# A graph kernel whose skip rows are projected in the middle from transposed rows kept in place of x, with evictions moved by a slot and the picks' one-hots made by ScalarE

### What does this kernel compute?

```python
h = relu(layernorm(x))
q, k, v, skip = h @ Wq.T + bq, h @ Wk.T + bk, h @ Wv.T + bv, h @ Wskip.T + bskip
rst  = edge_softmax_sum(q[src] . k[dst], v[src], dst)          # 4 heads of 64
g    = sigmoid(concat([skip, rst, skip - rst]) @ Wgate.T + bgate)
rst  = g * skip + (1 - g) * rst
x    = x + prelu(layernorm(rst) * ln_w + ln_b)
h2   = relu(layernorm(x))
neigh = segment_mean(h2[src] * edge_weight, dst)
out  = x + concat([neigh, h2]) @ W.T + b
```

### What does the change do?

Skip rows leave the front. ScalarE copies the turned tile into `xs[:, T, :]` instead of `hT`, where it stays. The second half's columns become 257: k and one column that holds `Wskip.T @ u`, which a new step `turn_gate` of VectorE forms once, ahead of the first tile, together with the constant `bskip . u`. VectorE then adds that constant to one column in place of the two operations on skip rows. SyncE loads the gate's weights ahead of the biases, and `bskip` once more as a row.

At the begin of the middle TensorE makes the skip rows tile by tile in banks 0 to 5 (two matmuls of 256 columns and one of a single row for the bias), and ScalarE copies them over `xs`, group by group ahead of that group's exponential. `fade_rows` of a group now comes behind the exponential of the next. The copies of W1 move behind the first normalised rows. The root of a group is taken a place earlier; evictions by ScalarE are those of groups 0 and 1 alone and stand a group later, VectorE has the rest; TensorE turns group 4 ahead of multiplying group 3.

In the last stage ScalarE builds the picks' one-hots: five squares of (node - src) and one relu of 1 minus that. VectorE only converts the sources, two steps earlier, and SyncE loads them 60 edge tiles ahead into two buffers.

```diff
-        wT = pj("wT", [P, 2, 4 * D])
+        KW = D + 1
+        wT = pj("wT", [P, 2, 2 * D + KW])
@@ scalar, front
-                    A.copy(hT[:, b, :, :].rearrange("p c n -> p (c n)"), bank[b][:, 0:2 * P]).then_inc(hT_ready, 1)
+                    A.copy(xs[:, T, :], bank[b][:, 0:2 * P]).then_inc(hT_ready, 1)
@@ tensor, front
-                    for n, (lo, hi) in enumerate(((0, 2 * D), (2 * D, 4 * D))):
+                    for n, (lo, hi) in enumerate(((0, 2 * D), (2 * D, 2 * D + KW))):
+                        if T == 0 and n == 1:
+                            pe.wait_ge(gate_turned, 1)
@@ vector, front
+                def turn_gate():
+                    dve.wait_ge(gate_in, 16)
+                    f(V.tensor_tensor(gate_u[:, :], gate[:, 0:D], gate[:, 2 * D:3 * D], ALU.add))
+                    dve.wait_ge(weights_copied, 6)
+                    for c in range(2):
+                        last = V.scalar_tensor_tensor(dot[:, c, :], wskT[:, c, :], 1.0, gate_u[:, :], ALU.mult, ALU.mult,
+                                                      accum_out=wT[:, c, 3 * D:3 * D + 1])
+                    last.then_inc(gate_turned, 1)
...
-                    V.tensor_tensor(xs[:, T, :], bank[3 + 2 * b][:, D:2 * D], bias[:, 3 * D:4 * D], ALU.add).then_inc(proj_read, 1)
-                    if T >= 1:
-                        dot_skip(T - 1)
+                    V.tensor_scalar(zs[:, T:T + 1], bank[3 + 2 * b][:, D:D + 1], skip_off[:, 0:1], None, ALU.add).then_inc(proj_read, 1)
@@ middle
-        BY_DVE = FIRST[LAST - 1]
+        BY_DVE = FIRST[LAST - 2]
@@ scalar, middle
                 for g, (lo, hi) in enumerate(GROUPS):
+                    for T in range(lo, hi):
+                        act.wait_ge(skip_done, T + 1)
+                        A.copy(xs[:, T, :], bank[T % 6][:, 0:D]).then_inc(skip_kept, 1)
+                    act.wait_ge(z_ready, g + 1)
+                    A.activation(zz[:, lo:hi], zz[:, lo:hi], ACT.Exp, scale=-1.0).then_inc(e_ready, 1)
                     if g >= 1:
                         fade_rows(g - 1)
-                    act.wait_ge(z_ready, g + 1)
-                    A.activation(zz[:, lo:hi], zz[:, lo:hi], ACT.Exp, scale=-1.0).then_inc(e_ready, 1)
+                root(0, centered1, rooted1)
+                fade_rows(LAST)
                 for g in range(LAST + 1):
-                    root(g, centered1, rooted1)
+                    if g >= 3:
+                        keeps(g - 3, 0, 1)
...
+                    if g < LAST:
+                        root(g + 1, centered1, rooted1)
@@ tensor, middle
+                for T in range(NT):
+                    if T >= 6:
+                        pe.wait_ge(skip_kept, T - 5)
+                    for c in range(2):
+                        T_.matmul(bank[T % 6][:, 0:D], xs[:, T, c * P:(c + 1) * P], wskT[:, c, :], start=(c == 0), stop=False)
+                    T_.matmul(bank[T % 6][:, 0:D], ones[0:1, :], bsk[0:1, :], start=False, stop=True).then_inc(skip_done, 1)
@@ scalar, last stage
+                def build_src(k, q):
+                    n = k * PIECES + q
+                    act.wait_ge(src_read, k + 1)
+                    if n >= 2:
+                        act.wait_ge(src_hot_used, n - 1)
+                    for j in range(NB):
+                        last = A.activation(src_hot[:, n % 2, j, :], src_f[:, :], ACT.Square, bias=node_id[:, q * NB + j:q * NB + j + 1], scale=-1.0)
+                    apart.follow(last)
+                    A.activation(src_hot[:, n % 2, :, :], src_hot[:, n % 2, :, :], ACT.Relu, bias=ones[:, 0:1], scale=-1.0).then_inc(src_hot_ready, 1)
```

More of the change, by code:

```diff
@@ L80, in gnn_kernel @@
         kx = sb("kx", [P, NT, D])
-        gate_u = sb("gate_u", [P, D])
+        wskT = sb("wskT", [P, 2, D])
+        bsk = sb("bsk", [1, D])
         gate_w = sb("gate_w", [P, D])
@@ L173, in gnn_kernel @@
         h_buf = tb("h_buf", [P, 2, D])
-        hT = tb("hT", [P, 2, 2, P])
         qv_out = tb("qv_out", [P, 2, 2 * D])
-        dot = tb("dot1", [P, 2, D])
+        dot = tb("dot1", [P, 3, D])
+        gate_u = tb("gate_u", [P, D])
         def moments(f, lo=0, hi=NT):
@@ L238, in _ @@
                 load_w(3, Wskip, ks_weights_in)
+                sp.dma_start(gate[:, :], Wgate[0, :].partition_broadcast(P)).then_inc(gate_in, 16)
                 for n, vec in enumerate((bq, bv, bk, bskip)):
@@ L305, in _ @@
                         act.wait_ge(weightsT, 2 * half + c + 1)
-                        A.copy(wT[:, c, half * 512:(half + 1) * 512], bank[2 * c + half][:, :]).then_inc(weights_copied, 1)
+                        if half == 0:
+                            A.copy(wT[:, c, 0:2 * D], bank[2 * c][:, :]).then_inc(weights_copied, 1)
+                        else:
+                            A.copy(wskT[:, c, :], bank[2 * c + 1][:, D:2 * D]).then_inc(weights_copied, 1)
+                            A.copy(wT[:, c, 2 * D:3 * D], bank[2 * c + 1][:, 0:D]).then_inc(weights_copied, 1)
                 def normalise(T, b):
@@ L458, in read_edges @@
                     V.tensor_tensor(e_start[:, :, 0], e_dst[:, :, 0], prev_f[:, :], ALU.not_equal)
-                    dve.wait_ge(gate_in, 16)
-                    V.tensor_tensor(gate_w[:, :], gate[:, D:2 * D], gate[:, 2 * D:3 * D], ALU.subtract)
-                    f(V.tensor_tensor(gate_u[:, :], gate[:, 0:D], gate[:, 2 * D:3 * D], ALU.add))
+                    f(V.tensor_tensor(gate_w[:, :], gate[:, D:2 * D], gate[:, 2 * D:3 * D], ALU.subtract))
                 def staircase():
@@ L519, in read_rows @@
                     V.tensor_scalar(row_any[:, :], bank[6][0:1, 0:STEPS], 1.0, NEG, ALU.min, ALU.mult).then_inc(pick_read, 1)
[L521 to L528, removed]
+                def turn_gate():
[6 more added lines that the diff above has]
+                    last.then_inc(gate_turned, 1)
+                    dve.wait_ge(bias_in, 64)
+                    f(V.scalar_tensor_tensor(dot[:, 2, :], bias[:, 3 * D:4 * D], 1.0, gate_u[:, :], ALU.mult, ALU.mult, accum_out=skip_off[:, 0:1]))
+                turn_gate()
                 def body(T, i, b, last):
@@ L1198, in _ @@
                     norm_rows(g)
+                    if g == 0:
+                        for k in range(2):
+                            act.wait_ge(w1_turned, k + 1)
+                            A.copy(w1T[:, 2 * k:2 * k + 2, :], bank[6 + k][:, :].rearrange("p (k d) -> p k d", k=2)).then_inc(w1_copied, 1)
+                    if g >= 3:
+                        keeps(g - 3, 1)
                     if g >= 2:
@@ L1203, in _ @@
                         root(g - 1, centered2, rooted2)
[L1204 to L1207 removed]
+                    if g < LAST:
+                        root(g + 1, centered1, rooted1)
+                relu_rows(LAST)
                 h2_rows(LAST - 1)
+                root(LAST, centered2, rooted2)
                 copies(LAST - 1)
[L1210 removed]
                 h2_rows(LAST)
@@ L1223, in _, with turn_rows @@
                 pe.wait_ge(w1_copied, 2)
-                for g in range(LAST + 1):
+                pe.wait_ge(skip_kept, NT)
+                def turn_rows(g):
                     for j, (lo, hi) in enumerate(TWOS[g]):
@@ L1244, in _ @@
                         last.then_inc(y_done, 1)
+                for g in range(LAST + 1):
+                    turn_rows(g)
+                    if g == LAST:
+                        multiply_rows(LAST - 1)
+                    if g != LAST - 1:
+                        multiply_rows(g)
             @block.sync
```

75 lines of the change are left out of this document (33 added, 42 removed).

### What does the profiler show before the change?

The page is one execution under the profiler, slowest core; times in us unless marked ns, Lnnn a source line. Parts: engine busy times, 40 slices in busy tenths (PEclk is TensorE's granted clock), DMA queues, the critical chain, the costliest instruction groups (busy, mean ns, idle before and its releaser), DMA issues. The chain is left out here.

```text
span 1364.5 us, 21536 instructions
## 1 busy us (share of the span) xinstructions
PE 1139.8 (84%) x4928; PEld 836.3 (61%) x4928; DVE 1111.5 (81%) x2953; ACT 605.4 (44%) x2275; POOL 818.0 (60%) x875
## 2 busy tenths in 40 slices
PE   6989689999999999999984056798988988888887
PEld 3434467777777777777762045576766766676664
DVE  5545579999999999999998983687888878777877
ACT  2112269988989989989993573000000000000000
POOL 3000677777777777777740001777777777777774
PEclk9999889999999999999997577899999999999988
DMA  7111577777777777777771012333333333333335
GB/s 194 39 47 73 168 204 208 206 208 207 210 204 209 207 208 208 205 207 209 208 219 39 0 46 72 106 107 107 108 108 107 109 106 107 109 106 108 109 105 156
DMA packets 76828, 193.15 MB, mean 142 GB/s; under 512 B 15682, under 2 KB 31970, under 8 KB 76708
## 3 DMA queue, kind: packets, MB, share of 16 engines
q0 software_dynamic: 54960, 168.60, 43.4%
q1 hardware_dynamic: 18238, 19.97, 4.7%
q10 hardware_dynamic: 3510, 3.20, 0.7%
HBM read 178.68 MB, written 13.03 MB: 141 GB/s over the span
## 5 line engine op out<-in xcount | busy, mean ns | idle before, releaser
L641 POOL DMA_INDIRECT ring<-qv_tab,v_src x440 | 425.1, 966 | 260.8 <-POOLq L210 125.1
L1297 POOL DMA_INDIRECT y_ring<-y_tab,e_idx x401 | 382.1, 953 | 264.0 <-POOLq L1038 142.2
L702 ACT ACTIVATE ring<-ring 128x64 f32<-128x64 f32 x1720 | 430.0, 334 | 0.0
L1438 DVE SCALAR_TENSOR_TENSOR kx<-bank,rdeg,kx 128x256 f32 x440 | 212.3, 483 | 106.4 <-PE bank L1394 98.7
L750 PE MATMUL bank<-kx,hotT 128*128 x880 | 238.9, 396 | 43.3 <-ACT hotT L659 43.3
L1394 PE MATMUL bank<-y_ring,hot 128*128 x880 | 234.2, 403 | 32.8 <-SPq L1318 17.4
L764 PE MATMUL bank<-ring,hot 128*128 128x261 f32 x880 | 256.7, 390 | 2.7 <-DVE acc L939 2.4
L750 PEld LDWEIGHTS bank<-kx,hotT 128*128 128x128 f32 x880 | 162.7, 193 | 98.6 <-issue 78.4
L1373 PE MATMUL bank<-acc,src_hot 128*128 128x256 f32 x750 | 184.6, 394 | 37.4 <-DVE src_hot L1418 37.4
L1394 PEld LDWEIGHTS bank<-y_ring,hot 128*128 128x128 f32 x880 | 165.4, 198 | 81.5 <-issue 61.2
L939 DVE TENSOR_TENSOR acc<-acc,bank 128x261 f32 x440 | 183.6, 417 | 10.9 <-PE bank L764 6.1
(11 more groups left out here) (228 smaller groups left out, 928.4 us busy)
## 6 DMA issues: line engine op xcount, KB each, us to landing
ring<-qv_tab,v_src POOLq DMA_INDIRECT x440, 3.7
y_ring<-y_tab,e_idx POOLq DMA_INDIRECT x401, 2.8
qv_tab<-qv_out SPq DMA_DIRECT2D x25, 256.0 KB, 2.0
y_tab<-acc SPq DMA_DIRECT2D x12, 256.0 KB, 2.1
out_dram<-kx ACTq DMA_DIRECT2D x24, 128.0 KB
xs<-in_x_dram SPq DMA_DIRECT2D x4, 640.0 KB, 12.4
kx<-in_x_dram SPq DMA_DIRECT2D x4, 640.0 KB
src_i<-in_src_dram SPq DMA_DIRECT2D x15, 64.0 KB, 3.0
```

The lines of the kernel that those rows point to most:

```text
L641: pool.indirect_dma_start(one_step(r, 0, 2 * D), None, qv_tab, bass.IndirectOffsetOnAxis(ap=v_src[:, r:r + 1], axis=0)).then_inc(got[r % R ...
L702: A.activation(part, part, ACT.Copy, scale=one_step(r, EX + h, EX + h + 1)).then_inc(scaled, 1)
L1297: pool.indirect_dma_start(y_ring[:, e % RH, :], None, y_tab, bass.IndirectOffsetOnAxis(ap=e_idx[:, e:e + 1], axis=0)).then_inc(y_got[e % R ...
L1438: V.scalar_tensor_tensor(row, bank[r % SB][:, 0:D], rdeg[:, bass.ds(tiles[r % U], 1)], row, ALU.mult, ALU.add).then_inc(sums_added, 1)
```

### What were the times without the change?

| | us |
|---|---|
| median of 3 executions (1361.84 to 1365.10) | 1363.66 |
| profiled execution, its own time | 1366.28 |
| its span, first to last instruction | 1364.5 |
| front, to the barrier | 141.6 |
| attention | 592.7 |
| middle | 110.8 |
| last stage | 519.4 |

### What happened to the run time?

The kernel now needs 0.95% less time.

The changed kernel takes 1350.1 us against 1362.8 for the kernel before on the same chip: a ratio of 0.9905 with a 95% interval of 0.9879 to 0.9932, 13 us less. The forecast was 1342. Two of this kernel's four executions (1386.4 and 1387.7 us, mean granted clock 0.92 instead of 0.94) and six of the eight of e3_vec and e4_early, in whose kept traces TensorE's granted clock is 0.50 (1.2 GHz) from the second skip tile to the last, took 29 to 38 us longer and are left out of every number here; in none of the 29 executions with the bias over 128 rows (e1_k128 and the runs built on it) did that happen.

A forecast was written before the change was run, and what follows sets the result against it. Bounds taken: TensorE mostly in the front, VectorE's list in the middle, picks with steps beside nearly equal gathers in the last stage. Front -20.5, middle +5, last stage -6 sum to -21.5: 1363.7 becomes 1342 us, range 1335 to 1347.

The forecast's parts named there:

- Front: Front stage: smaller TensorE passes and a shorter VectorE list gain 20.5 us, bounds 17 and 24.
- The gain of 1.1 up to 36 us: Front, up to the first pick at 36.34 us: VectorE is the bound, and its shorter list gains 1.1 us.
- rival 5: Front: the low clock at 62 to 75 us goes too, worth 3.4 us; 1338.6 us in all; chance 0.12.
- Middle: Middle stage: skip rows delay the first mix, part of which comes back; a loss of 5 us, bounds 3.5 and 10.
- 25 x 6 passes of 256 columns: 1.29 us per tile: Middle: TensorE's price for making the skip rows at the full clock, 32.2 us in all.
- The order of roots and evictions: Middle: a root one place earlier removes VectorE waits of 1.47 and 2.81 us, leaving 5.5 us of delay.
- Last stage: Last stage: one-hots built by ScalarE mostly end TensorE's 37.4 us of waits; gain 5 to 7 us, taken as 6.
- The floor: Last stage: GpSimd's gathers at 1.25 us each let no more through, so VectorE's 82 us saved are worth no more.
- Rival 1: Last stage ends as before, something other than the pieces holding TensorE and VectorE in the tail; 1348 us; chance 0.13.
- 3 (late pieces): Last stage: ScalarE's pieces come late; about 1410 us at 1.5 us of TensorE wait per piece; chance 0.05.
- Rival 2: Middle: the low clock stays through the skip rows, the middle grows by 32 us more; 1374 us; chance 0.05.
- Rival 4: Front: half its gain is lost to another chain, such as moments and root or `qv_tab` stores; 1352 us; chance 0.07.

The follow-up runs named there:

- e3_vec: The changed kernel with the picks' one-hots built by VectorE again, the earlier, doubled source loads kept: 1360.5 us in its one execution to compare.
- e4_early: The changed kernel with ScalarE's exponentials in the middle no longer behind all skip copies of their group, one-row bias kept: 1328.8 us in its one execution to compare.
- e1_k128: The changed kernel with the skip rows' bias matmul over 128 zero-padded rows instead of one row: 1341.0 us.
- e8_wide: e1_k128 with the front's second matmul group at 512 columns again, 255 of them read by nobody, VectorE's shorter list kept: 1358.6 us.
- e5_both: The changed kernel with the bias over 128 rows of e1_k128 and the exponential order of e4_early together: 1330.5 us.
- e7_tail: e1_k128 with the middle's roots, evictions and multiplications in the order of the kernel before: 1346.5 us.

### Why was the prediction right and where it was wrong?

**Front, right, in part by luck.** Forecast -20.5, measured -21.3. The passes of tiles 5 to 8 and 11 to 25 and of the waits behind tiles 9 and 10 were 17.3 of that sum (3.4 + 12.9 + 1.72 - 0.7), and e8_wide takes 17.2 back, 15.6 of them in those places and 1.6 ahead of the first pick. Against the kernel before, the sum's own terms gave 18.1 of 20.5. The gain of 1.1 up to 36 us did not come (36.66 against 36.34), and tiles 11 to 25 with the last adds gave 11.6 of 12.5. In exchange the low clock behind `starts` went, which was rival 5: 1.00 instead of 0.74, worth 3.3 us where 3.4 had been priced. As far as these traces show it goes with the shorter wait ahead of `starts` (1.59 us instead of 2.13) and not with shorter passes, since it went in e8_wide too. Why the 1.1 us are missing stays open. The edge list comes 1.1 us late here, but in e5_both, with the same order of loads, only 0.2 late (23.43 against 23.21 for VectorE's first step on it), and the first pick stands at 36.65 all the same.

**Middle, the step that failed.** "25 x 6 passes of 256 columns: 1.29 us per tile" takes the two one-row passes for ordinary ones. They cost 0.39 us more per tile, 9.9 us in all. The path was right: ScalarE passes group 3's exponential at 752.58, behind 23 tiles of 1.685 us. By its own sign, a middle of over 121 us, the prediction was wrong here: it is 122.4. The trace of before had the form: the own rows of the last stage end in such a bias, and their timeline shows it:

```profile
1306.50 1.03 PE L1362 MATMUL bank<-w1T,ownT 128*128 128x256 f32 x4
1307.45 0.69 PE L1363 MATMUL bank<-b1s,ones 1*128 1x256 f32 x2
1308.08 0.70 PE L1394 MATMUL bank<-y_ring,hot 128*128 x2
```

From the four passes' start to the next matmul's it is 1.58 us, not 1.29; the chain-of-waits row showed only the four. With the one-row passes made ordinary (e1_k128) the rest of the term holds: the first mix comes 31.05 us behind the start where 31 was forecast, the middle is +4.4 where +5 was. That its time of 1341.0 lies so near to 1342 is partly chance: attention is 1.4 us shorter than before in its trace, and it ran on another chip. The order of roots and evictions, which the forecast counted as the way in which some of the delay comes back, is worth some 6 us (e7_tail).

The Trainium skill ("TensorE: Matmul & The Clock Gate", "LDWEIGHTS (loading the stationary operand)") says that a load's time goes by its columns and that the number of rows does not matter. Here the loads themselves do not differ to the worse (0.29 us for two of one row, 0.41 for two of 128), but what stands between them does: 0.33 us of idle time ahead of each change of rows. The Trainium skill ("TensorE: Matmul & The Clock Gate", "The mechanism") lets a load run ahead of matmuls where it goes to another row group or to the background weight buffer, and then says that a load overlaps running matmuls only where the row group differs. In e1_k128 128-row loads follow each other beside 128-row matmuls with no idle time. The measurements decide.

**Last stage, right.** Forecast -6, measured -7.0; undone, it costs 7 to 10. Of the waits for one-hots 12.0 us stay where "no waits" was written. The floor was named too: gathers are now late, the last add stands 6.3 us behind the last gather's issue where "within 6" was written, and the runs with 399 and 404 gathers move the stage with them. A piece takes ScalarE 2.34 us where 2.5 was assumed, as two pieces without a wait between them show:

```profile
1010.01 1.57 ACT L1366 ACTIVATE src_hot<-src_f,node_id 128x128 f32<-128x128 f32 x5 [3.30 <-DVE src_f L1461]
1011.61 0.83 ACT L1368 ACTIVATE src_hot<-src_hot,ones 128x640 f32<-128x640 f32 x1
1012.35 1.55 ACT L1366 ACTIVATE src_hot<-src_f,node_id 128x128 f32<-128x128 f32 x5
```

A square of 128 columns takes 389 ns. The Trainium skill ("ScalarE: Activation LUTs", "What ACT_TABLE_LOAD costs") gives 280 ns and 0.833 per column, an estimate of 387: the trace agrees. The Trainium skill's rule that such work belongs on VectorE ("ScalarE: Activation LUTs", "Rules for kernel authors") would have cost 7 to 10 us here, where ScalarE was nearly idle and VectorE's list was what came late.

**Rivals.** Rival 1 (the last stage ends as before) and 3 (late pieces) did not come. Rival 2, the low clock, did not come in the execution read here: while skip rows were made the granted clock is 1.00 (714 to 756 us). What the prediction set against it, that a fall would end inside the stretch, does not hold in general: in e3_vec's trace the clock is 0.50 from 715 to 790 us with TensorE busy throughout. Rival 4 did not come; rival 5's mechanism did, and made up for what the front's own terms lacked.

**The sum.** The span fell by 16.3 us where 21.5 was forecast, 6.8 of it missing in the middle and 1.8 found in the front and the last stage. The median of 1350.1 lies between the ends of the wider range (1334 to 1352), but above the forecast's own 1335 to 1347. The medians differ by 12.7; the profiled execution of before (1366.28) lay 3.5 us above the median that it is now compared with (1362.75).

### What carries over to other kernels?

Price a matmul by the timeline from one start to the next in the place where it will stand, among neighbours of its own shape, and not by its passes: a small accumulating matmul (a bias of one row) between full ones costs 0.39 us more than its passes, and zero-padding it to 128 rows takes that away. When work is put at the begin of a stage, look at what stands behind it in each engine's list: here exponentials of 0.2 us, each behind its group's copies, cost the stage 10 us (115.0 against 104.8), and moving them cost nothing. When a chain that was late is cured, the next one is known from the idle time that the other engines had in front of it, and one count changed up and down shows that it holds the stage.

### What did the runs show of the hardware?

- Two fp32 passes of 256 columns take 0.43 us over 128 rows (1.29 per tile less 0.86) and, between 128-row matmuls, lengthen a tile by 0.82 us over one row (1.685 less 0.86); 16 columns over one row still lengthen it by 0.52 (1.38 less 0.86).
- ScalarE's square with a bias per partition: 389 ns at 128 columns, 1.57 us for five in a row.
